# One graph-and-expert network on one core: per-pair statistics on VectorE inside the layer of 32 experts, normalisation on GpSimd, and a last graph layer that opens with transposes

### Which function is being tuned?

```
x = x + L2_ffn(layernorm(x))        # 32 experts: the layer where the change acts
x = x + L3_gnn(layernorm(x), adj)   # last graph layer: opens with this layernorm
x = x + L3_ffn(layernorm(x))

def layernorm(x):   # no gain, no shift
    m, v = mean(x, -1), var(x, -1)
    return (x - m) / sqrt(v + 1e-5)

def L2_ffn(x):      # E = 32, H = 32
    idx = argmax(x @ router_w.T + router_b, -1)
    h = relu(einsum('nd,ndh->nh', x, W1[idx]) + b1[idx])
    return relu(einsum('nh,nhd->nd', h, W2[idx]) + b2[idx])

def L3_gnn(x, adj):
    H = x @ W.T + b
    e = (H @ a_src)[:, None] + (H @ a_dst)[None, :] + a_b
    e = where(adj == 0, -inf, leaky_relu(e, 0.2))
    return softmax(e, 1) @ H
```

### What was edited?

In the layer of 32 experts VectorE takes the statistics of the pair finished before (two tiles) after the third choice of each pair, and those of the last pair after the loop; GpSimd makes moments, reciprocal deviation and normalised rows of that pair in eleven operations. VectorE's loop over the pairs is written out, with constants in its waits and addresses, where it was a hardware loop. TensorE ends the block with 12 products into an unused PSUM bank. In the first stage of the last graph layer VectorE's statistics and normalisation and GpSimd's power are gone, and TensorE no longer waits for normalised rows; chunks, transposes, products and copies stay.

```diff
--- before.py
+++ after.py
@@ -108,6 +108,13 @@
     return ap.unsqueeze(2).to_broadcast([ap.shape[0], ap.shape[1], n])
 
 
+def keep_running(nc, K, bank, n):
+
+
+    for _ in range(n):
+        nc.tensor.matmul(K.PS[:, bank, 0:P], K.IDENT[:], K.ONES[:], start=True, stop=True)
+
+
 def open_stage(nc, name):
 
 
@@ -218,7 +225,7 @@
 
 
 def norm_project_stage(nc, K, name, W, n, per, dest, bias=None, twice=False, affine=False, row=None,
-                       loads=(), arrival=None, fill=None, rows_in=None):
+                       loads=(), arrival=None, fill=None, rows_in=None, normed_in=False):
 
 
 
@@ -296,12 +303,14 @@
 
                 if row is not None and row[3] is None:
                     link(nc.vector.tensor_copy(row[0], row[4].to_broadcast(row[0].shape)))
-                variance(0)
+                if not normed_in:
+                    variance(0)
                 for c in range(len(chunks)):
 
-                    if c + 1 < len(chunks):
+                    if c + 1 < len(chunks) and not normed_in:
                         variance(c + 1)
-                    norm(c)
+                    if not normed_in:
+                        norm(c)
                     if bias is not None and c:
                         take(c - 1)
                 if bias is not None:
@@ -326,7 +335,7 @@
             def _(pool):
                 if arrival:
                     arrival.fetch(pool, 0)
-                for c, (t0, k) in enumerate(chunks):
+                for c, (t0, k) in enumerate(chunks if not normed_in else ()):
                     if arrival and c + 1 < len(chunks):
                         arrival.fetch(pool, c + 1)
                     pool.wait_ge(var_ready, c + 1)
@@ -336,7 +345,10 @@
             @block.tensor
             def _(pe):
                 for c in range(len(chunks)):
-                    pe.wait_ge(normed, c + 1)
+                    if not normed_in:
+                        pe.wait_ge(normed, c + 1)
+                    elif c == 0 and row is not None:
+                        pe.wait_ge(dve, 1)
                     for g, t, k in ending_in(tgroups, c):
                         if g >= 3:
 
@@ -1505,7 +1517,7 @@
         SB = sb("scores", [P, NP], F32)
         WS = sb("source_weights", [P, P], F32)
         norm_project_stage(nc, K, "p3", K.WP3[:], P + 2, 3, lambda t, k: HP[:, t:t + k, :], bias=K.BP3[:],
-                           row=(WS[:], K.BP3[:, P:P + 1], SB, None, K.WP3[:, P:P + 1]))
+                           row=(WS[:], K.BP3[:, P:P + 1], SB, None, K.WP3[:, P:P + 1]), normed_in=True)
         SEND = sb("send", [P, T], I32)
         weighted_sum_stage(nc, K, HP, SB, SEND, D["slots3"], out, prefetch)
 
@@ -1999,8 +2011,29 @@
         with sems:
             ready, hidden, active, chosen, used, added, dve = (sem("ready"), sem("hidden"), sem("active"), sem("chosen"),
                                                                sem("used"), sem("added"), sem("dve"))
-            biased = sem("biased")
+            biased, stats_ready, moved, pooled = sem("biased"), sem("stats_ready"), sem("moved"), sem("pooled")
+            ST, M = sb("stats", [P, 2, 6], F32), sb("moments", [P, 6, 2], F32)
             with nc.Block() as block:
+
+                @block.gpsimd
+                def _(pool):
+                    plink = Link(pool, pooled)
+                    for c in range(T // 2):
+                        pool.wait_ge(stats_ready, c + 1)
+                        nc.gpsimd.tensor_tensor(M[:, 1, :], ST[:, :, 1], ST[:, :, 4], ALU.subtract)
+                        nc.gpsimd.tensor_tensor(M[:, 0, :], ST[:, :, 1], ST[:, :, 4], ALU.add)
+                        plink(nc.gpsimd.tensor_tensor(M[:, 2, :], ST[:, :, 2], ST[:, :, 5], ALU.add))
+                        nc.gpsimd.tensor_scalar(M[:, 0, :], M[:, 0, :], 0.5, None, ALU.mult)
+                        plink(nc.gpsimd.tensor_tensor(M[:, 3, :], M[:, 1, :], M[:, 1, :], ALU.mult))
+                        nc.gpsimd.tensor_scalar(M[:, 3, :], M[:, 3, :], 0.25, LN_EPS, ALU.mult, ALU.add)
+                        plink(nc.gpsimd.tensor_scalar(M[:, 2, :], M[:, 2, :], 1.0 / P, None, ALU.mult))
+                        plink(nc.gpsimd.tensor_tensor(M[:, 4, :], M[:, 2, :], M[:, 3, :], ALU.add))
+                        plink(nc.gpsimd.tensor_tensor(M[:, 5, :], M[:, 4, :], K.NEG_HALF[:, 0:2], ALU.pow))
+                        for a in range(2):
+                            last = nc.gpsimd.tensor_scalar(K.XN[:, 2 * c + a, :], K.X[:, 2 * c + a, :], M[:, 0, a:a + 1],
+                                                           M[:, 5, a:a + 1], ALU.subtract, ALU.mult)
+                        plink(last)
+                        nc.gpsimd.sem_inc(moved, 1)
 
                 @block.tensor
                 def _(pe):
@@ -2030,6 +2063,7 @@
                                 last = nc.tensor.matmul(K.PS[:, 4 + a, 0:P], OHT[:, bass.ds(2 * P * c + a * P, P)], BS[:, s, :],
                                                         start=False, stop=(s == 2))
                         last.then_inc(biased, 1)
+                    keep_running(nc, K, 7, 12)
 
                 @block.scalar
                 def _(act):
@@ -2054,16 +2088,34 @@
                     v.sem_inc(chosen, RING)
                     v.sem_inc(used, RING)
                     v.sem_inc(added, 1)
-                    with v.Fori(0, T // 2) as c:
+
+                    def choose_step(c, k):
+                        v.wait_ge(active, HT * c + k + 1)
+                        v.wait_ge(used, HT * c + k + 1)
+                        nc.vector.scalar_tensor_tensor(G[:, k % RING, :], EB[:, 2 * P * c:2 * P * (c + 1)], EP[:, k:k + 1],
+                                                       G0[:, k % RING, :], ALU.is_equal, ALU.mult).then_inc(chosen, 1)
+
+                    def statistics(c):
+
+
+                        v.wait_ge(added, c + 1)
+                        if c > 1:
+
+                            v.wait_ge(moved, c - 1)
+                        for a in range(2):
+                            last = nc.vector.bn_stats(ST[:, a, :], K.X[:, 2 * c + (a - 2), :])
+                        last.then_inc(stats_ready, 1)
+
+                    for c in range(T // 2):
                         for k in range(HT):
-                            v.wait_ge(active, HT * c + k + 1)
-
-                            v.wait_ge(used, HT * c + k + 1)
-                            nc.vector.scalar_tensor_tensor(G[:, k % RING, :], EB[:, bass.ds(2 * P * c, 2 * P)], EP[:, k:k + 1],
-                                                           G0[:, k % RING, :], ALU.is_equal, ALU.mult).then_inc(chosen, 1)
+                            choose_step(c, k)
+                            if k == 2 and c:
+                                statistics(c)
                         v.wait_ge(biased, c + 1)
-                        x = K.X[:, bass.ds(2 * c, 2), :]
+                        x = K.X[:, 2 * c:2 * (c + 1), :]
                         nc.vector.scalar_tensor_tensor(x, K.PS[:, 4:6, 0:P], 0.0, x, ALU.max, ALU.add).then_inc(added, 1)
+                    statistics(T // 2)
+
 
 
 def pair_route_stage(nc, K, name, LG, E, R, BLOCK, NB, W, ROWS, SEND, WROW, EXPERT_F):
```

### What does the profiler show before the change?

One profiled execution on the slowest core, in us unless ns is written; L12 is line 12 of the kernel. 1 busy time (PEld: TensorE's weight loads), 2 busy tenths in 40 slices (PEclk: granted clock), 3 DMA queues, 4 the chain that ended last, 5 costly groups with the idle time before them and its releaser, 6 DMA issues. The chain is left out here.

```text
span 2048.0 us, 32309 instructions
## 1 busy us (share of the span) xinstructions
PE 1671.5 (82%) x10527; PEld 1313.9 (64%) x10528; DVE 1354.0 (66%) x3358; ACT 962.9 (47%) x1124; POOL 415.0 (20%) x439
## 2 busy tenths in 40 slices
PE   4698899888883798579999967993798797899676
PEld 2354555555553687479999956772455676799665
DVE  4853999999997444665666664446324546678747
ACT  1533999999981243433333313341432343665322
POOL 1000000000001447121333345661001001002335
PEclk9799999999995699789999978996897899999888
DMA  5696222222271125830000005652000000401142
GB/s 218 252 427 202 49 61 60 60 60 60 60 130 41 57 83 151 235 109 1 11 12 13 12 19 177 195 168 67 0 0 24 1 0 0 114 11 32 50 115 67
DMA packets 156146, 174.28 MB, mean 85 GB/s; under 512 B 71863, under 2 KB 135425, under 8 KB 151959
## 3 DMA queue, kind: packets, MB, share of 16 engines
q1 hardware_dynamic: 141679, 136.91, 22.8%
q0 software_dynamic: 13808, 33.86, 5.1%
q10 hardware_dynamic: 576, 2.52, 0.3%
HBM read 125.00 MB, written 50.91 MB: 86 GB/s over the span
## 5 line engine op out<-in xcount | busy, mean ns | idle before, releaser
L768 ACT ACTIVATE head_loop_step<-head_loop_scores,head_loop_bigd 128x1664 fp8e4<-128x1664 f32 x232 | 371.0, 1672 | 18.1 <-DVE head_loop_masked L791 16.3
L833 PE MATMUL psum<-head_loop_masked,head_loop_parts 128*102 128x512 fp8e4 (+1 forms) x1664 | 328.8, 350 | 53.4 <-DVE head_loop_masked L791 52.5
L833 PEld LDWEIGHTS psum<-head_loop_masked,head_loop_parts 128*102 128x102 bf16 x1664 | 184.8, 130 | 193.4 <-issue 98.5
L791 DVE TENSOR_TENSOR head_loop_masked<-head_loop_step,edge 128x416 uint32<-128x416 uint32 x416 | 225.8, 591 | 1.9 <-ACT head_loop_step L768 1.9
L810 DVE TENSOR_SCALAR head_loop_step<-head_loop_scores,head_loop_negd 128x1664 uint8<-128x1664 f32 x184 | 199.9, 1086 | 4.5 <-DMA head_loop_scores<-head_scores 4.5
L1243 ACT ACTIVATE cosine_probs<-psum 128x512 f32<-128x512 f32 x169 | 100.9, 597 | 207.8 <-PE psum L1404 185.9
L1427 PEld LDWEIGHTS psum<-g_x,cosine_masked 128*128 128x128 f32 x1352 | 174.2, 191 | 11.6 <-DVE cosine_masked L1277 3.9
L1427 PE MATMUL psum<-g_x,cosine_masked 128*128 128x129 f32 x1352 | 180.3, 276 | 0.2
L1404 PE MATMUL psum<-normed_t,g_qt 128*128 (+1 forms) x684 | 177.2, 383 | 3.8 <-DVEq L1270 3.8
L1277 DVE SCALAR_TENSOR_TENSOR cosine_masked<-edge,cosine_probs 128x512 f32<-128x512 f32 (+1 forms) x169 | 121.5, 719 | 79.9 <-ACT cosine_probs L1243 41.4
L1829 PE MATMUL psum<-g_hp,weighted_weights 128*128 128x129 f32 x1352 | 158.2, 278 | 5.8 <-DVE weighted_weights L1769 5.6
(11 more groups left out here) (445 smaller groups left out, 2830.1 us busy)
## 6 DMA issues: line engine op xcount, KB each, us to landing
edge<-in_adj SPq DMA_DIRECT2D x15, 1664.0 KB, 12.4
expert_slots<-zero SPq DMA_DIRECT2D x1, 14784.0 KB, 54.2
head_loop_scores<-head_scores SPq DMA_DIRECT2D x16, 832.0 KB
head_loop_parts<-head_parts SPq DMA_DIRECT2D x16, 663.0 KB, 7.5
normed<-in_adj SPq DMA_DIRECT2D x6, 1664.0 KB, 10.7
g_a<-in_adj SPq DMA_DIRECT2D x5, 1664.0 KB, 10.8
f0m_w<-in_f_w SPq DMA_DIRECT2D x25, 257.0 KB, 3.2
head_parts<-g_xall SPq DMA_DIRECT2D x1, 5304.0 KB, 17.9
```

What stands on the lines that cost most here:

```text
L768: nc.scalar.activation(ST[:, step % RING, :].bitcast(FP8), SB[:, q, :], ACT.Sigmoid, bias=BD[:, j, h:h + 1], scale=BIG, saturate=False).th ...
L791: nc.vector.tensor_tensor(ME[:, slot, :].rearrange("p (t i) -> p t i", i=P).bitcast(U32), ST[:, step % RING, :].rearrange("p (t i) -> p t ...
L833: last = nc.tensor.matmul(K.PS[0:C, 4 * q + b, 0:n], XH[:, q, j, :], ME[:, masked_slot(q, j), at:at + n].bitcast(FP8), start=(j == 0), sto ...
```

### What were the times without the change?

| what | value |
|---|---|
| median of 3 runs | 2049.22 us (2047.85 to 2050.72) |
| profiled execution, its own time | 2049.77 us |
| its span in the trace | 2048.0 us |
| TensorE busy over the span | 1671.5 us (82%) |
| VectorE busy over the span | 1354.0 us (66%) |
| GpSimd busy over the span | 415.0 us (20%) |
| loop over 13 pairs, first relu to end of the last addition | 1603.7 to 1718.3 us |
| from one pair's addition to the next pair's | 8.69 us |
| from one choice to the next inside a pair, in step with TensorE | 0.88 us |
| first stage of the last graph layer, to its last row of scores | 1718.7 to 1747.9 us |
| TensorE granted clock, 1700 to 1717, 1717 to 1726, 1726 to 1732, 1732 to 1740 us | 1.00, 0.81, 0.72, 1.00 |

### Did it help?

Change in run time: -0.17%.

Over 20 runs of each kernel the median went from 2051.21 us to 2047.96 us, a ratio of 0.9983 with a 95% interval of 0.9976 to 0.9989: by the ratio 3.5 us faster, between 2.3 and 4.9. That is short of the 0.2% that was forecast as likeliest, and of the 5.6 us summed. The time lies inside the forecast range by 0.04 us, at its upper end (2048.0); the range was counted from a median of 2049.22 us of three runs, where twenty runs gave 2051.21.

A forecast was written before the change was run, and what follows sets the result against it. TensorE was taken to set the pace inside a pair, waiting for VectorE only between pairs, and TensorE and ScalarE to bound later chunks. Gains of 3.0 + 1.4 + 1.2 = 5.6 us gave 2043.6 us, range 2039.5 to 2048.0.

The forecast's parts named there:

- the 0.2% that was forecast as likeliest: Whole kernel: faster by over 0.2% with chance 0.63, within 0.2% 0.30, slower by over 0.2% 0.07.
- the 5.6 us summed: Whole kernel: gains of 3.0 us between pairs, 1.4 us before the first transpose and 1.2 us in the first chunk.
- The seam: Between two pairs, from addition to next choice: writing out the loop saves 0.25 us at each of 12, 3.0 us.
- The statistics between choices: Behind each pair's third choice: two statistics, 0.56 us, cost nothing, as the fourth choice would still end in time.
- the 0.5 us a pair that was feared: Slower case: GpSimd and VectorE contend in SBUF, pairs 0.5 us longer, last chain 2 us longer, no seam gain; 2055 us.
- The opening: From last addition to the last graph layer's first transpose: 4.7 us instead of 6.15, a gain of 1.4 us.
- the price of GpSimd's chain: Last pair, ahead of the first transpose: power 0.72 us, each normalisation about 0.45, eight small operations some 2 us.
- The first stage of the last graph layer: First chunk 3.4 us instead of 4.65, without waits or lower clock, gain 1.2 us; later chunks gain nothing.

The follow-up runs named there:

- with the clock held on both sides: Loop written out, 2 and 20 products holding the clock, normalisation left in its stage, against the kernel before: 0.9979; whole change with 22 products instead of 12: 0.997.
- the kernel with the normalisation moved alone: The whole change, but VectorE's loop over the pairs a hardware loop again from the second pair on; ratio to the kernel before 1.0007 (0.9998 to 1.0017).

### Why the forecast's direction was right and its size too large

**The main cause.** VectorE's hardware loop over the 13 pairs stood on the path between two pairs, and writing it out is what made the kernel faster. With only that loop written out, the kernel took 0.9985 of the time before (0.9976 to 0.9994); with everything but that (the hardware loop kept for twelve of the thirteen pairs), it took 1.0007 (0.9998 to 1.0017); with both, 0.9983 (0.9976 to 0.9989), which is 3.5 us. In the trace a pair went from 8.69 to 8.21 us, and the way from the first relu to the last addition from 114.2 to 108.2 us.

**The sum, right by luck.** The forecast added 3.0 us for the seams between pairs, 1.4 us for an earlier first transpose and 1.2 us for the first chunk of the last graph layer, 5.6 us in all. By the traces the gain up to the last row of scores is just that, 6.0 + 0.1 - 0.5 = 5.6 us, but none of the three terms is right: the first came out 3.0 us larger, and the other two 1.3 and 1.7 us smaller. The weighted sum behind, for which nothing was reckoned, then gave back another 1.1 us.

**The seam, forecast at 0.25 us each and 3.0 us in all: right in kind, half in size.** The forecast took the 0.26 us of issue time between the addition and the next choice. Measured were 0.48 us for each of 12 seams, 5.8 us, and 6.0 us in the whole loop. The choice starts 0.34 us behind the addition's start where it was 0.68, because two operations that follow each other without loop work also overlap at their ends: besides the 0.26 us of idle, 0.08 us of the 0.42 us addition is hidden. And the addition itself starts 0.54 us behind the start of the bias products where it was 0.68. The register operation ahead of it (0.075 us in the trace) is gone, which is about half of that 0.14 us; nothing here separates the rest. By the Trainium skill, "Advanced Engine Details and Errata", section Control Flow Timing, a branch takes about 51 ns and one with a comparison about 108 ns. The trace of the kernel before has the loop's compare-and-branch 13 times, at a median of 56 ns, about half of the latter figure, so the branch is a small part of the 0.48 us.

**The statistics between choices cost nothing: right.** They take 0.48 us behind the third choice, the fourth ends in time, and TensorE waits as little (0.28 us) with them as without them. GpSimd beside VectorE did not slow the pair either: a choice took 0.484 us on average against 0.482, and at most 0.517. GpSimd paid: a normalisation beside which a choice ran took 1.09 us, the others 0.79. By the Trainium skill, "SBUF — State Buffer", section "SBUF: two separate sides", the two engines lock a shared pair of ports against each other when a VectorE operation has two inputs in SBUF, and whichever starts first gets the pair for its whole instruction. The trace agrees that they hold each other up, but here by 0.30 us for a choice of 0.48 us, and nearly all at GpSimd's cost; the 0.5 us a pair that was feared did not come.

**The opening, forecast to come 1.4 us sooner: wrong, it came 0.14 us sooner.** The first transpose came 6.43 us behind the start of the last addition, where it was 6.57. The step that failed is the price of GpSimd's chain. It was put at about 3.6 us (0.72 for the power, 0.9 for two normalisations, 2 for the rest) and 0.5 us for the end of the block. The chain took 4.3 us, with 1.6 us for the two normalisations. From its end to the first transpose another 1.1 us passed instead of 0.5: 0.8 us to the next stage, and 0.3 us for VectorE's copy of the source weights, for which the first transpose now waits. With the chain of the last pair left out, the first transpose came 3.77 us behind the addition, so it is this chain that holds it. An engine that works off the path for twelve pairs stood on the path for the thirteenth.

**The first stage of the last graph layer, forecast 1.2 us shorter: wrong, it was 0.5 us longer.** The forecast judged that without its waits for normalised rows, and without the part at the lower clock, the first chunk would run in 3.4 us, and that the later chunks would stay as they were. The waits did go. The step that failed is the clock: that the lower level would be gone was taken for granted, and no term priced it. TensorE had been idle for 3.6 us behind its 12 products, its clock fell to 1.2 GHz 0.7 us behind the start of the first transpose, and stayed there for 6.8 us. Before, a stretch at 1.2 GHz just as long had begun 1.9 us ahead of the first transpose. The first chunk took 4.5 us instead of 4.9, and the second 7.3 us instead of 6.4. With 22 products instead of 12 the clock held at 2.4 GHz, the first chunk took 2.98 us and the second 6.4, the stage took 20.96 us instead of 23.42, and the kernel took 0.997 of the time before (0.9961 to 0.998).

**What the moved normalisation is worth.** With the falling clock 0.4 us, which no timing here can tell from nothing; with the clock held on both sides, by the traces, 1.9 us (29.26 against 27.39 us from the last addition to the last row of scores), with ratios to the kernel before of 0.9979 (0.997 to 0.9988) and 0.997 (0.9961 to 0.998), whose intervals overlap.

**The rest of what was given back.** The weighted sum behind it opens with TensorE idle in every kernel here. In the two traces some 3.4 us of its products' way was at 1.2 GHz before and 5.3 us after; here are the kernel before and then the kernel after (window, length, busy us of PE, PEld, DVE, ACT, POOL, granted clock, DMA share, GB/s):

```profile
1756.70:1760.00 3.30, 3.26 (x15) 2.92 (x16) 3.30 (x3) 3.30 (x4) 0.00 (x0) 0.50 0.77 174
```

```profile
1752.00:1758.50 6.50, 5.20 (x24) 4.86 (x25) 5.44 (x5) 6.09 (x6) 0.00 (x0) 0.50 0.75 171
1758.50:1759.00 0.50, 0.50 (x6) 0.50 (x6) 0.50 (x1) 0.00 (x0) 0.00 (x0) 0.92 0.75 171
```

The way from its first to its last product became 0.9 us longer, 172.6 to 173.5. No run here held the clock in that stage, but over the eight profiled executions this way grows with the part of it at 1.2 GHz: 172.6 us with 3.4 us at that level, 172.9 with 4.0, 173.2 with 4.6, 173.4 to 173.5 with 5.0 to 5.3, and 173.8 with 5.9. Only the kernel with the normalisation moved alone stands aside, with 173.7 us and 8.5 us at 1.2 GHz, 3.4 of them in a second stretch near the end. That is a relation in the traces, and no experiment on the clock of this stage. The traces then leave 4.5 us of gain up to the last product, and the timing, 3.5 us with an interval of 2.3 to 4.9, agrees. Open is the wait for output scatters near the end, 4.5 us in the profiled execution after and absent in that before. It was 3.0 us or more in three of the five profiled executions with the moved normalisation and 0.4 us in a fourth; of the three without, one had 0.5 us and two had none. One execution each can't tell whether the change makes it more frequent. Nor was it tried to settle why the clock's stretches began where they did.

### What carries over to other kernels?

Where engines hand work round a ring, look at the seam between two turns of a hardware loop on the engine whose first operation the others wait for: writing out that one loop was worth 0.48 us a turn, though the row called only 0.26 us of it issue. Work moved to another engine "between" other work is free only for the turns that have something behind them; price the last turn by itself, with the rates of that engine for that operation, and its barrier. And when a change moves an idle time of TensorE, read the granted clock across the stage behind it, since a gain there can be taken back by a stretch at 1.2 GHz that falls on work instead of on waiting.

### What did the runs show of the hardware?

- GpSimd's subtract-and-multiply of 128x128 f32 with two per-partition operands took 0.79 to 0.80 us alone and 1.09 us where one of VectorE's choices ran beside it, while the choice took its usual 0.48; the same on VectorE took 0.34 us. A 128x256 f32 multiply of two tensors on GpSimd took 0.70 us, so halving it gave the wrong price.
- VectorE's compare-and-branch of a hardware loop took 56 ns, but writing out the loop saved 0.48 us a turn.
- After 3.6 us of idle time the clock fell only 0.7 us behind the start of the next work; with 1.37 us (22 products) or 0.93 us (last pair left out) of recorded idle time ahead of the first transpose it didn't fall in the stage at all.
- Twelve products in 2.94 us did not keep the clock up, and moved its fall from 2.5 us ahead of the first transpose to 0.7 us behind it, for 0.3 us of the stage; 22 products in 5.18 us kept it up and gained 2.5 us there.
